# Three attentions and two mixtures of experts: masks by POOL selects, row maxima from wide to narrow, transpositions far ahead, value weights joined

## The chip, the cores and the metric

The kernel runs on all 8 cores of one Trainium2 chip. Two cores share each batch of the input and do the same work on it; nothing passes between cores. The metric is the device time of the slowest core in microseconds. Three runs of the kernel before took 472.39, 458.77 and 472.37 us, the median is 472.37.

## The reference

The input is x, 4 x 512 x 128. Six blocks follow each other, each added to x: a feed-forward block made of a causal latent attention and a mixture of 8 experts, an attention without a mask, the same feed-forward block again, a sparse mixture of attentions, four layers of additive attention with an MLP, and the sparse mixture again. What the change touches:

```
# causal latent attention, 16 heads of 8
scores = einsum('bqhd,bkhd->bhqk', q, k) / sqrt(hd)
scores = where(causal, scores, -1e9)
out = einsum('bhqk,bkhd->bqhd', softmax(scores), v)
# attention without a mask: the same without the where
# sparse mixture, 8 heads e, each with its 64 chosen tokens
Q, K, V = split(einsum('beki,eij->bekj', Xg, Wqkv), 3)
AV = einsum('bekm,bemd->bekd', softmax(masked scores), V) * topk_vals
out[chosen tokens] += einsum('bekj,eji->beki', AV, Wo)
```

The causal mask keeps a key only if it is not behind the query's position. In the mixture the value weights and Wo meet through AV alone, with no nonlinearity between them. It is applied twice with the same weights.

## The kernel before, in words

A core holds 512 tokens as 4 tiles of 128. `attention` (from L347) is called three times: mla1 and mla2 causal, att without a mask. Heads are worked in 8 pairs (p), and four heads, two pairs, make a quad (g). Each engine has its own list of steps; all lists are cut from one table, `timed`: every step has a number, the steps are sorted by it, and each engine runs those that it knows, in this order. Semaphores between them do the rest.

The steps of a pair are these. `turn_max` (L786): TensorE transposes the query parts and the key parts (L781) of the pair into PSUM bank 0. `turn_max_out`: ACT copies them out, first the queries (L597), then the keys in two halves (L603). `max`: TensorE makes scores of a query tile with the keys (L807), and DVE takes the maximum of each row (L714 causal, adding a wide mask; L717 without). There are 8 of these in a pair, 2 heads x 4 tiles. In the causal case tile t needs only 128(t+1) keys, and they come in the order 128, 128, 256, 256, 384, 384, 512, 512. `max_rows`: POOL splits the maxima in three bf16 parts and writes them among the query parts (L533 to L542). `turn_q`: TensorE transposes the query parts again (L781), now with the maxima, into the same bank 0, and DVE copies them to qT (L723). `score`: TensorE makes keys x queries (L827), in the causal case followed by a matmul that adds the mask to the diagonal block (L830), and ACT takes the exponential into probs (L614). `av`: TensorE mixes the values (L842, f32, four heads side by side) for a quad. `av_out`, `o`, `o_out` turn and normalise the output (L619, L851, L729, L732). At the end of a causal attention POOL makes the base "y" (L553, L556) and DVE adds the projection (L748).

Before TensorE writes bank 0 (in `turn_max` and `turn_q`), `wait_x_free` makes it wait until what was last written there has been copied out: ACT's `k_sb` of that pair, or DVE's `q_sb`.

`experts` (L932) starts with eight matmuls that only keep TensorE busy (`keep_clock`, L133), while DVE and POOL normalise and ACT waits. `mosa` (L1183) ends with: the transposed probabilities, copied out by ACT and DVE (L1367, L1470); V^T x probs into a bank (L1618); its copy, half by ACT, half by DVE (L1369, L1475); in the first mixture two small folds for the next block (L1843, L1847); the product with Wo (L1629); scaling (L1376, L1479); the scatter (L1639).

## Time and profile before

| | us |
|---|---|
| three runs | 458.77, 472.37, 472.39 |
| the profiled execution | 458.56 |
| its span, slowest core (core 5) | 456.8 |
| its span, core 0 | 453.3 |
| busy on core 5: TensorE, DVE, ACT, POOL | 414.9, 285.9, 229.8, 121.6 |

The rows below are of core 5. A timeline row gives start, length, engine, line and operation; merged neighbours stand in one row with their count. Two matmul records of an f32 product are its two passes. TensorE's lengths overlap, since its matmuls are pipelined; the distance of starts is the pitch. What stands in square brackets is the idle time of the engine just before, and who ended it.

### The profile page before, as it was taken

To read this page: it belongs to the slowest core of one execution; us is meant where nothing else is said; L and a number is where in the kernel's file an instruction comes from. 1 tells how busy PE (TensorE), PEld (TensorE's weight loads), DVE (VectorE), ACT (ScalarE), POOL (GpSimd) and SP (SyncE) were. 2 spreads that over 40 slices of the span, in tenths; PEclk is the share of its full clock that TensorE was granted. 3 is DMA by queue.
4 is the path that set the end of the run, shared out by engine and by line. 5 is a ranking of instruction groups with operands and counts; after the bars stand their busy time and mean duration, and the time that the engine had idled before them with its cause. 6 is when DMAs were issued, how large, how long until landed. Compare 5 with 4: busy or idle time off the path is not lost.

```text
span 456.8 us, 9097 instructions; the slowest of 8 cores (453.2 to 456.8 us)
## 1 busy us (share of the span) xinstructions
PE 414.9 (91%) x3159; PEld 259.9 (57%) x3159; DVE 285.9 (63%) x1089; ACT 229.8 (50%) x504; POOL 121.6 (27%) x310
## 2 busy tenths in 40 slices
PE   8979888999899998979889999999899999897796
PEld 3545445677333323545445677776687878573275
DVE  5867734338988852867735337954758585828842
ACT  2677763425499864677763334334263636251121
POOL 4221151621011030121141004401535263537000
PEclk9999999999999999999999999999999999989999
DMA  5830000000000000000000962000000000000000
GB/s 118 243 104 3 2 1 0 1 1 2 0 2 0 2 1 1 0 2 2 1 2 6 235 144 80 0 3 1 2 2 0 1 2 0 2 0 1 0 3 24
DMA packets 13949, 11.40 MB, mean 25 GB/s; under 512 B 1288, under 2 KB 12880, under 8 KB 13904
## 3 DMA queue, kind: packets, MB, share of 16 engines
q1 hardware_dynamic: 13216, 10.50, 8.7%
q8 instruction: 25, 0.41, 0.4%
q10 hardware_dynamic: 688, 0.33, 0.3%
q14 instruction: 20, 0.16, 0.1%
HBM read 10.56 MB, written 0.26 MB: 24 GB/s over the span
## 4 chain that ended last, share of the span: by engine, by line
PE 59%; DVE 22%; issue 7%; ACT 6%; POOL 5%; DMA 1%; DVEq 0%; POOLq 0%; ACTq 0%
PE bank L1157 6%; PE bank L842 6%; PE bank L133 5%; PE bank L1142 5%; PE bank L2420 4%; PE bank L781 3%; DVE masked L714 3%; PE bank L827 3%; PE bank L2454 3%; DVE att_rowmax L717 3%; PE bank L807 3%; DVE mosa_work L1419 3%; DVE mosa_best L1417 2%; PE bank L2380 2%; PE bank L1639 2%
## 5 line engine op out<-in xcount | busy, mean ns | idle before, releaser
L714 DVE CUSTOM_DVE_ANT_0 masked<-bank,mask_wide 128x128 bf16<-128x128 f32 (+3 forms) x128 | 57.3, 487 | 23.8 <-PE bank L807 22.9
L133 PE MATMUL bank<-blank 128*128 128x512 bf16 x245 | 64.9, 383 | 4.1 <-DVE mosa_work L1419 3.3
L614 ACT ACTIVATE mla_probs<-bank 128x512 f32<-128x512 f32 (+1 forms) x96 | 48.0, 531 | 24.6 <-PE bank L830 23.3
L717 DVE TENSOR_REDUCE att_rowmax<-bank 128x1 f32<-128x512 f32 x64 | 40.6, 682 | 8.1 <-PE bank L807 8.1
L614 ACT ACTIVATE att_probs<-bank 128x512 f32<-128x512 f32 x64 | 35.1, 616 | 11.2 <-PE bank L827 10.9
L133 PEld LDWEIGHTS bank<-blank 128*128 128x128 bf16 x245 | 22.4, 101 | 26.1 <-DVE mosa_work L1419 7.3
L807 PE MATMUL bank<-attn_kT,mla_qT_max 128*128 128x128 bf16 (+3 forms) x128 | 34.4, 301 | 2.2 <-DVE mla_rowmax L714 1.4
L1157 PEld LDWEIGHTS bank<-expert_w,moe_hidden 128*128 128x128 f32 x256 | 30.6, 192 | 7.8 <-issue 5.7
L827 PE MATMUL bank<-mla_qT,attn_kT 128*128 128x512 bf16 (+3 forms) x128 | 33.5, 300 | 0.0
L1038 ACT ACTIVATE moe_hidden<-bank 128x512 f32<-128x512 f32 x32 | 17.2, 597 | 30.0 <-PE bank L1142 29.9
L1095 DVE SCALAR_TENSOR_TENSOR y<-bank,moe_gates,y 128x128 f32<-128x128 f32 x48 | 13.5, 344 | 29.0 <-PE bank L1157 29.0
L1157 PE MATMUL bank<-expert_w,moe_hidden 128*128 128x128 f32 x256 | 31.0, 276 | 0.4 <-ACT moe_hidden L1038 0.4
L781 PE MATMUL bank<-identb,attn_q_parts 128*128 128x128 bf16 x192 | 18.8, 220 | 13.0 <-POOL attn_q_parts L542 9.9
L1142 PE MATMUL bank<-moe_hT,expert_w 128*128 128x512 f32 x64 | 29.9, 595 | 0.0
L781 PEld LDWEIGHTS bank<-identb,attn_q_parts 128*128 128x128 bf16 x192 | 12.1, 97 | 28.7 <-POOL attn_q_parts L542 19.4
L603 ACT COPY attn_kT<-bank 64x512 bf16<-64x512 bf16 x48 | 27.8, 580 | 0.3
L807 PE MATMUL bank<-attn_kT,att_qT_max 128*128 128x512 bf16 x64 | 23.7, 381 | 1.9 <-DVE att_rowmax L717 1.4
L827 PE MATMUL bank<-att_qT,attn_kT 128*128 128x512 bf16 x64 | 23.9, 383 | 1.1 <-ACT att_probs L614 0.8
L830 PE MATMUL bank<-mask_kq,identb 128*128 128x128 bf16 x128 | 24.5, 219 | 0.0
L533 POOL CAST mla_nm_hi<-mla_rowmax 128x8 bf16<-128x8 f32 x16 | 3.0, 190 | 79.5 <-DVE mla_rowmax L714 79.5
L842 PE MATMUL bank<-mla_probs,attn_v_ones 128*32 128x512 f32 (+3 forms) x256 | 21.8, 441 | 0.0
L2420 PE MATMUL bank<-add_hT,add_w 128*128 128x256 f32 x64 | 17.3, 418 | 0.7 <-ACT add_hT L2153 0.7
(406 smaller groups left out, 861.3 us busy)
## 6 DMA issues: line engine op xcount, KB each, us to landing
mosa_w_qkv<-in_L_ffn_Wqkv SPq DMA_DIRECT2D x1, 1536.0 KB
expert_w<-in_L_ffn_w SPq DMA_DIRECT2D x1, 1024.0 KB, 9.1
add_wp<-in_L_attn_Wp SPq DMA_DIRECT2D x4, 256.0 KB, 6.5
add_w<-in_L_attn_W SPq DMA_DIRECT2D x4, 256.0 KB, 8.5
add_w<-in_L_attn_W SPq DMA_DIRECT2D x1, 1024.0 KB, 14.9
mosa_w_out<-in_L_ffn_Wo SPq DMA_DIRECT2D x1, 512.0 KB
add_wqk<-in_L_attn_Wq SPq DMA_DIRECT2D x1, 512.0 KB, 6.0
add_wqk<-in_L_attn_Wk SPq DMA_DIRECT2D x1, 512.0 KB, 6.8
```

Source lines behind the costliest of these rows:

```text
L133: pe.matmul(bank[:, :], k.blank[:, 0:P], k.blank[:, :], start=True, stop=True)
L603: ins = act.copy(kT[own, p % KEY_BUFS, i - 1, :], TK[own, :])
L614: act.activation(probs[:, g % 2, 2 * (p % 2) + j, at[kt]:at[kt] + w], S2[n % 3][:, 0:w], ACT.Exp).then_inc(probs_sb.sem, 1)
L714: dve.tensor_tensor_reduce(k.masked[:, n % 4, 0:keys(t)], S1[n % 3][:, 0:keys(t)], k.mask_wide[:, N - keys(t):N], 1.0, NEG, ALU.add, ALU.m ...
L717: dve.tensor_reduce(row, S1[n % 3][:, 0:keys(t)], AX.X, ALU.max).then_inc(max_read.sem, 1)
L781: ins = pe.transpose(dst[:, P * t:P * t + P], parts[:, t, 2 * p:2 * p + 2, :].rearrange("p h s -> p (h s)"), k.identb[:, :])
L807: ins = pe.matmul(S1[n % 3][:, 0:keys(t)], qT_max[:, p % QUERY_BUFS, P * t:P * t + P], kT[:, p % KEY_BUFS, j, 0:keys(t)], start=True, stop ...
L827: ins = pe.matmul(out[:, col:col + w], kT[:, p % KEY_BUFS, j, P * kt:P * kt + P], qT[:, buf, p % 2, q_from(kt):N], start=True, stop=not ca ...
L842: ins = pe.matmul(AV[32 * j:32 * j + 32, q_from(kt):N], v_ones[:, kt, 4 * g + j, :], probs[:, g % 2, j, at[kt]:at[kt] + w], start=kt == ke ...
L1142: ins = pe.matmul(hid_bank(e, c)[:, :], w1[:, e, P * c:P * c + P], hT[:, :], start=True, stop=True)
L1157: ins = pe.matmul(dst, hidden[:, e % 2, c, P * t:P * t + P], w2[:, e, c, :], start=c == 0, stop=c == CH - 1)
L2420: pe.matmul(UP[n % len(UP)][:, 0:HN], w.w1[:, i, P * c:P * c + P], hT2[:, HN * h:HN * h + HN], start=True, stop=True).then_inc(hid_ps.sem, 1)
```

## The change

In the causal attentions the mask matmuls (L830) and their mask are gone. ACT exponentiates the unmasked diagonal blocks, and POOL then puts zeros above the diagonal of each (`select`), and the mixtures wait for the selects instead of the exponentials. The maxima of a pair are taken from 512 keys down to 128. POOL writes the three parts straight among the query parts, in four steps instead of six. In all three attentions `turn_max` gets other numbers in the table, about nine earlier, and there are six buffers of turned queries (before 3) and of keys (before 5). In the mixtures the value weights are multiplied with Wo ahead of time, in the experts' stages: transposed in the first, multiplied in the second, each copied out by ACT; the mixture then mixes joined values and needs no product with Wo.

```diff
-KEY_BUFS = 5
-QUERY_BUFS = 3
+KEY_BUFS = 6
+QUERY_BUFS = 6
...
+        def max_tile(i):
+
+            return NT - 1 - i if causal else i
...
-            timed.append((max(first - 10.3, -2 + 4.5 * p), ("turn_max", p)))
-            timed += [(max(first - 9.3, -1 + 4.5 * p) + 0.8 * i, ("turn_max_out", p, i)) for i in range(3)]
-            timed += [(first + 2 * t + j, ("max", p, t, j)) for t in range(NT) for j in range(2)]
+            timed.append((max(first - 19.2, -2 + 3.6 * p), ("turn_max", p)))
+            timed += [(max(first - 18.2, -1 + 3.6 * p) + 0.8 * i, ("turn_max_out", p, i)) for i in range(3)]
+            timed += [(first + 2 * i + j, ("max", p, i, j)) for i in range(NT) for j in range(2)]
             timed += [(first + 7.1, ("max_rows", p)), (first + 10.9, ("turn_q", p)), (first + 11.9, ("turn_q_out", p))]
             timed += [(first + START + r * 8 / R, ("score", p, r)) for r in range(R)]
+            timed += [(first + START + (r + 1) * 8 / R, ("select", p, r)) for r in range(R)]
...
-            timed += [(e + (1.5 if final else 2.3), ("av", g, kt)) for e, kt in zip(ends, key_order)]
+            behind = 2.0 if final and causal else 1.5 if final else 3.0 if causal else 2.3
+            timed += [(e + behind, ("av", g, kt)) for e, kt in zip(ends, key_order)]
...
-                    pool.tensor_copy(nm_hi[:, hs, :], rowmax[:, hs, :]).then_inc(max_part.sem, 1)
+                    pool.tensor_copy(rows(0), rowmax[:, hs, :]).then_inc(max_part.sem, 1)
...
+                def select_step(b, p, r):
...
+                    pool.wait_ge(probs_sb.sem, probs_sb(b, n + 1))
+                    pool.affine_select(out=own, in_=own, compare_op=ALU.is_ge, fill=0.0, base=0,
+                                       pattern=[[0, len(kts)], [1, P]], channel_multiplier=-1).then_inc(causal_sb.sem, 1)
...
-                                        qT[:, buf, p % 2, q_from(kt):N], start=True, stop=not causal)
-                        if causal:
-                            ins = pe.matmul(out[:, col:col + P], k.identb[:, :], k.mask_kq[:, :],
-                                            start=False, stop=True)
+                                        qT[:, buf, p % 2, q_from(kt):N], start=True, stop=True)
...
-                    pe.wait_ge(probs_sb.sem, probs_sb(b, R * (2 * g + 1) + done + 1))
+                    ready = causal_sb if causal else probs_sb
+                    pe.wait_ge(ready.sem, ready(b, R * (2 * g + 1) + done + 1))
...
+def turn_values(pe, k, banks):
+
+    for g in range(2):
+        for i in range(VALUE_GROUP):
+            ins = pe.transpose(banks[g][:, D * i:D * i + D], k.w_qkv[:, VALUE_GROUP * g + i, 2 * D:3 * D], k.ident[:, :])
+        ins.then_inc(k.values_ps, 1)
...
+def join_values(pe, k, banks):
...
+            ins = pe.matmul(banks[g][:, D * i:D * i + D], k.w_vT[:, e, :], k.w_out[:, e, :], start=True, stop=True)
...
-                keep_clock(pe, k, bank[7], 8)
+                if name == "moe1":
+                    turn_values(pe, k, VALUES)
+                else:
+                    join_values(pe, k, VALUES)
...
-                for i in range(PAIRS):
-                    for e2 in range(2):
-                        rows = slice(MK * e2, MK * e2 + MK)
-                        ins = pe.matmul(AVT[e2][:, MK * i:MK * i + MK], v[rows, i, :], probsT[rows, i, :],
-                                        start=True, stop=True)
...
-                if make_rot:
-                    fold_rows(pe, k, SCORES[0], 3)
-                pe.wait_ge(s_asb, 2)
...
-                    ins = pe.matmul(PRE[h][half, at:at + D], avT[:, e % 2, i, :], w_out[:, e, :], start=True, stop=True)
+                    ins = pe.matmul(PRE[h][half, at:at + D], probsT[half, i, :], v[half, i, :], start=True, stop=True)
...
+                if make_rot:
+                    fold_rows(pe, k, SCORES[0], 3)
+                    keep_clock(pe, k, bank[6], 1)
+                else:
+                    keep_clock(pe, k, bank[6], 3)
```

How the table moves the work is seen on TensorE in the opening of the first causal attention. L781 (L793 in the change) transposes query parts and key parts, L807 (L819) makes scores for the maxima, L133 fills. Before, behind the opening's eight fillers:

```order
L807 MATMUL bank<-attn_kT,mla_qT_max 128x128 x2
L807 MATMUL bank<-attn_kT,mla_qT_max 128x256
L781 MATMUL bank<-identb,attn_q_parts 128x128 x4
L781 MATMUL bank<-identb,attn_k_parts 128x128 x4
L807 MATMUL bank<-attn_kT,mla_qT_max 128x256
L807 MATMUL bank<-attn_kT,mla_qT_max 128x384 x2
L807 MATMUL bank<-attn_kT,mla_qT_max 128x512 x2
L781 MATMUL bank<-identb,attn_q_parts 128x128 x4
L781 MATMUL bank<-identb,attn_k_parts 128x128 x4
L807 MATMUL bank<-attn_kT,mla_qT_max 128x128 x2
L807 MATMUL bank<-attn_kT,mla_qT_max 128x256
L133 MATMUL bank<-blank 128x512 x4
```

The next row is the first `turn_q`, query parts alone. In the change, from behind the transpositions of pair 1 to that `turn_q`:

```order
L819 MATMUL bank<-attn_kT,mla_qT_max 128x384 x2
L819 MATMUL bank<-attn_kT,mla_qT_max 128x256 x2
L793 MATMUL bank<-identb,attn_q_parts 128x128 x4
L793 MATMUL bank<-identb,attn_k_parts 128x128 x4
L819 MATMUL bank<-attn_kT,mla_qT_max 128x128 x2
L819 MATMUL bank<-attn_kT,mla_qT_max 128x512
L793 MATMUL bank<-identb,attn_q_parts 128x128 x4
L793 MATMUL bank<-identb,attn_k_parts 128x128 x4
L819 MATMUL bank<-attn_kT,mla_qT_max 128x512
L819 MATMUL bank<-attn_kT,mla_qT_max 128x384
L133 MATMUL bank<-blank 128x512 x4
L793 MATMUL bank<-identb,attn_q_parts 128x128 x4
```

Three transpositions for maxima (pairs 1, 2 and 3) stand ahead of the first `turn_q`, where there were two.

On ACT, the steps of one pair behind the opening. Before:

```order
L614 ACTIVATE mla_probs<-bank 128x512
L597 COPY mla_qT_max<-bank 128x512
L614 ACTIVATE mla_probs<-bank 128x512
L603 COPY attn_kT<-bank 64x512 x2
L614 ACTIVATE mla_probs<-bank 128x512 x2
L614 ACTIVATE mla_probs<-bank 128x256 x2
```

In the change:

```order
L626 ACTIVATE mla_probs<-bank 128x512
L609 COPY mla_qT_max<-bank 128x512
L615 COPY attn_kT<-bank 64x512
L626 ACTIVATE mla_probs<-bank 128x512
L615 COPY attn_kT<-bank 64x512
L626 ACTIVATE mla_probs<-bank 128x512 x2
L626 ACTIVATE mla_probs<-bank 128x256 x2
```

The first key copy stands ahead of the second exponential, the second one still behind it.

On POOL, one pair of the causal loop in the change; before, it held the six steps L533 to L542 and nothing else:

```order
L536 CAST attn_q_parts<-mla_rowmax 128x2x4
L538 TENSOR_TENSOR mla_nm_rest<-mla_rowmax,attn_q_parts 128x8
L540 CAST attn_q_parts<-mla_nm_rest 128x2x4
L542 TENSOR_TENSOR attn_q_parts<-mla_nm_rest,attn_q_parts 128x2x4
L553 AFFINE_SELECT mla_probs<-mla_probs 128x128 x2
L553 AFFINE_SELECT mla_probs<-mla_probs 128x2x128 x2
L553 AFFINE_SELECT mla_probs<-mla_probs 128x128 x2
```

The selects are of the pair before, and the base "y" stands behind the last of them.

## Rows read from the trace of the kernel before

**Rows 1.** Cores: span from first to last instruction, mean granted TensorE clock

```profile
core 0: 453.3 us, clock 0.999
...
core 5: 456.8 us, clock 0.996
```

**Rows 2.** Busy time by engine from first to last turn_q, mla1; granted clock

```profile
23.37:63.14 39.77, 33.82 (x333) 18.90 (x334) 27.23 (x117) 28.40 (x58) 7.69 (x42) 1.00 0.09 26
```

**Rows 3.** TensorE's timeline, transpositions of query parts in mla1

```profile
20.91 0.38 PE L781 MATMUL bank<-identb,attn_q_parts 128*128 128x128 bf16 x4 [0.29 <-ACT attn_kT L603]
...
23.37 0.40 PE L781 MATMUL bank<-identb,attn_q_parts 128*128 128x128 bf16 x4 [0.29 <-POOL attn_q_parts L542]
...
28.69 0.40 PE L781 MATMUL bank<-identb,attn_q_parts 128*128 128x128 bf16 x4 [1.15 <-POOL attn_q_parts L542]
...
30.06 0.40 PE L781 MATMUL bank<-identb,attn_q_parts 128*128 128x128 bf16 x4 [0.21 <-DVE mla_qT L723]
...
57.54 0.40 PE L781 MATMUL bank<-identb,attn_q_parts 128*128 128x128 bf16 x4 [0.16 <-POOL attn_q_parts L542]
...
63.14 0.40 PE L781 MATMUL bank<-identb,attn_q_parts 128*128 128x128 bf16 x4 [1.02 <-POOL attn_q_parts L542]
```

**Rows 4.** POOL's timeline at the end of mla1

```profile
61.82 0.19 POOL L533 CAST mla_nm_hi<-mla_rowmax 128x8 bf16<-128x8 f32 x1 [4.33 <-DVE mla_rowmax L714]
...
63.17 0.54 POOL L551 TENSOR_SCALAR w_qkv_in<-w_qkv_in 128x128 f32<-128x128 f32 x1
...
64.82 3.13 POOL L556 TENSOR_SCALAR y<-x,mla_mv,mla_scale 128x128 f32<-128x128 f32 x4
```

**Rows 5.** TensorE's timeline, opening of the first experts

```profile
73.82 1.89 PE L133 MATMUL bank<-blank 128*128 128x512 bf16 x8
75.59 0.44 PE L1129 MATMUL bank<-ident,moe_h 128*128 128x128 f32 x2
```

**Rows 6.** Groups by shape, DVE maxima, 35.17 to 46.8: busy us, mean ns | idle before

```profile
L714 DVE CUSTOM_DVE_ANT_0 masked<-bank,mask_wide 128x512 bf16<-128x512 f32 x4 | 2.6, 685 | 1.0 <-PE bank L807 1.0
L714 DVE CUSTOM_DVE_ANT_0 masked<-bank,mask_wide 128x384 bf16<-128x384 f32 x4 | 2.1, 551 | 0.0
L714 DVE CUSTOM_DVE_ANT_0 masked<-bank,mask_wide 128x256 bf16<-128x256 f32 x4 | 1.7, 424 | 2.6 <-PE bank L807 2.5
...
L714 DVE CUSTOM_DVE_ANT_0 masked<-bank,mask_wide 128x128 bf16<-128x128 f32 x4 | 1.1, 288 | 0.1
```

**Rows 7.** ACT's timeline, one turn_max copied out in mla1

```profile
31.48 0.58 ACT L597 COPY mla_qT_max<-bank 128x512 bf16<-128x512 bf16 x1
31.95 0.62 ACT L614 ACTIVATE mla_probs<-bank 128x512 f32<-128x512 f32 x1
32.44 0.58 ACT L603 COPY attn_kT<-bank 64x512 bf16<-64x512 bf16 x1
```

**Rows 8.** POOL's timeline, two selects of masks in the opening

```profile
10.08 0.29 POOL L274 TENSOR_SCALAR_AFFINE_SELECT mask_wide<-mask_wide 128x128 f32<-128x128 f32 x1
10.33 0.29 POOL L276 TENSOR_SCALAR_AFFINE_SELECT mask_kq<-mask_kq 128x128 bf16<-128x128 bf16 x1
```

**Rows 9.** DVE's timeline, the last addition of mla1

```profile
72.36 0.80 DVE L748 TENSOR_TENSOR y<-bank,y 128x256 f32<-128x256 f32 x2 [1.79 <-PE bank L880]
```

**Rows 10.** Timelines at the end of the first mixture and of the last

```profile
316.91 0.63 ACT L1376 ACTIVATE mosa_pre<-bank,mosa_inverse 128x128 f32<-128x128 f32 x2 [0.27 <-PE bank L1629]
...
318.02 3.84 PE L1639 MATMUL bank<-mosa_pre,mosa_scatter 128*128 128x128 f32 x32
...
446.23 1.11 PE L1618 MATMUL bank<-mosa_probsT,mosa_v 64*128 64x64 f32 x16
...
447.86 1.09 PE L1629 MATMUL bank<-mosa_w_out,mosa_avT 128*64 128x128 f32 x16 [0.52 <-DVE mosa_avT L1475]
```

**Rows 11.** TensorE's timeline, the same twelve records on core 5, then core 0

```profile
401.60 4.44 PE L2420 MATMUL bank<-add_hT,add_w 128*128 128x256 f32 x12
...
399.76 2.81 PE L2420 MATMUL bank<-add_hT,add_w 128*128 128x256 f32 x12
```

## What I predict, before the changed kernel ran

> **What bounds the kernel now.** I read the list of cores first. The slowest core's span is 456.8 us, an undisturbed one's 453.3 [rows 1]. I sum against the profiled execution's 458.56 us. It lies beside the lowest of the three runs shown (458.77); their median, 472.37, is 13.8 above it. Two per cent, about what a measurement can tell from no change, is 9.2 us.
>
> Next the busy times between the first and the last transposition of the query parts in the first causal attention: seven pairs of heads in 39.77 us, 5.68 a pair. TensorE is busy 33.8, DVE 27.2, ACT 28.4 and POOL 7.7 [rows 2]. No engine is full. So a loop of waits sets the pace, not a sum, and I looked for that loop in the timelines.
>
> TensorE's two kinds of transposition (L781) share PSUM bank 0. "turn_max" of a pair fills it until ACT has copied queries and keys out; "turn_q" fills it until DVE has copied it. In the opening, turn_max of pair 2 starts at 20.91 and turn_q of pair 0 at 23.37, 2.46 later [rows 3]; the three ACT copies lie between. Turn_q of pair 1 is at 28.69, so the step from 0 to 1 is 5.32. The last step, with no turn_max in it, is 63.14 - 57.54 = 5.60 [rows 3]; between them the same timeline has turn_q at 34.01, 40.05, 45.96 and 52.00. Behind a turn_q DVE reads one more maximum and copies qT, and only then is the bank free: turn_max of pair 4 starts at 30.06, 1.37 behind turn_q [rows 3]. POOL's six steps for the max rows begin at 61.82 [rows 4] and turn_q starts at 63.14, right behind them: 1.3 us. That is today's loop: turn_q, DVE copy, scores, two 512-wide max reads, POOL, turn_q.
>
> **Part by part, causal attentions (twice).** (a) The mask matmuls (L830, 128 wide, eight a pair) are gone. Eight 512-wide fillers took 1.77 us to the next start [rows 5], 0.22 each; a quarter as wide is 0.055, so 0.44 us of TensorE a pair. TensorE idled about 0.85 us a pair, so this alone saves little. What it does is let the two other edits pay.
>
> (b) Maxima wide to narrow. Behind the qT copy DVE now has 256, 256, 128 and 128 columns instead of 384, 384, 512 and 512. With mean durations of 0.42, 0.29, 0.55 and 0.69 [rows 6], of which successive reads overlap 0.07, that is 1.1 us instead of 2.2. POOL has four steps instead of six, about 1.05 instead of 1.3. The read just ahead of the copy is 384 wide instead of 256, +0.13: turn_q to the freed bank becomes 1.37 [rows 3] + 0.13 = 1.5. A step without turn_max is then 1.5 + 1.1 reads + 0.3 of matmul-to-read latency and bank waits + 0.2 + 1.05 on POOL + 0.05 = about 4.2; where 512- and 384-wide mixtures (1.0 us each) stand in TensorE's row, 4.9. I take 4.9, 4.65, 4.9 for the three such steps, against 5.54 and 5.60 now.
>
> (c) Turn_max far ahead. The order on TensorE shows turn_max of pair 3 now ahead of turn_q of pair 0. Each of these waits for the three copies of the one before in bank 0. So the first turn_q comes one link of 2.46 us later: 23.37 + 2.46 = 25.8. This is a cost that the six buffers cannot remove, as it is the one PSUM bank that is waited for. DVE and POOL have been done for 2 us by then.
>
> (d) In a step that has a turn_max, ACT now does exp, query copy, key copy, exp, key copy before the bank is free. By the starts in its rows an exp takes 0.49 and the query copy 0.47 [rows 7]; for a key copy I take 0.58, the same copy's length: 0.49 + 0.47 + 0.58 + 0.49 + 0.58 = 2.6 us. The loop is 1.5 (bank free) + 0.45 (the turn, 0.38 for each four [rows 3], overlapping) + 0.11 (a max matmul, half of a 512-wide one) + 0.42 (from a score to its exponential, my estimate from two scores of 0.22) + 2.6 = 5.1 us, longer than the 4.2 through POOL. With mixtures or the turning of the output in the way: 5.4 and 5.3. So steps 0 to 4: 5.1, 5.1, 5.4, 5.3 (now 5.32, 5.32, 6.04, 5.91), then 4.9, 4.65, 4.9 (now 6.04, 5.54, 5.60). Sum 35.4, now 39.77: 4.4 less. The late start gives 2.5 back: 1.9 us gained at the last turn_q.
>
> (e) The selects. The two selects of 128 columns in the opening took 0.29 each with 0.25 between starts [rows 8]. Per pair: four of one block at 0.27, two of two blocks at about 0.4, 1.9 us; with the max rows 3.0 of some 5, so hidden in the steady part. They are not hidden at the end: the last mixture waits for the last select, +0.4. The "y" base of POOL stands behind them: in the first attention 63.17 to 67.95 [rows 4], 4.8 us that now starts after the last select, while the final DVE addition at 72.36 [rows 9], 9.2 behind the last turn_q, needs it. The last exp ends about 4.9 after turn_q (six exps behind scores that start at 1.0, one mixture of 1.0 ahead of the last two), the last select 0.4 later. 5.3 + 4.8 = 10.1 against 9.2 + 0.35 = 9.6, when the projection is ready: +0.5 in the first attention, 0 in the second, which has no 0.54 us weight scaling there. As bounds for a block on POOL I take 0.25 (the pitch) and 0.78 (3.13/4, the one-input scaling of 128x128 [rows 4]); the select's own row is nearest.
> The Trainium skill (GPSIMD Engine Reference, Elementwise — side-by-side cycle accounting) says that data-dependent branching costs POOL about 12 cycles an element; for a select done so, an estimate by that page is 1.3 us a block, and POOL would be the bound. The select's row speaks against it.
>
> Net: first causal attention -1.9 + 0.35 + 0.5 = -1.05, second -1.9 + 0.35 = -1.55.
>
> **Attention without a mask.** Same table, so its first turn_q also gets the extra link. Its reads take 0.6 each, so most of the link hides: I count +0.7 at the start. One turn_max (0.45) leaves the steps that TensorE fills: net +0.2, between -1 and +1.5.
>
> **Mixtures.** The AV^T round trip falls out of the chain. In the last mixture L1618 starts at 446.23, L1629 at 447.86, with the copy between [rows 10]. Eight matmuls of the same width take L1618's place, so everything behind moves by 447.86 - 446.23 = 1.63 us; the filler matmuls (0.65) still fit below the scaling. In the first mixture the row fold (1.08 us) now stands behind these matmuls, and ACT takes its rows before it scales "pre". ACT's scaling started at 316.91 and L1639 at 318.02 [rows 10]. Now ACT starts at about 316.6 and is done at 317.2: 0.75 gained, not 1.9. Sum -2.4.
>
> **Experts.** Eight transpositions replace eight fillers [rows 5] in the first: shorter, and what follows at 75.59 waits for DVE anyway. ACT's two copies (0.59 each) are over by then. In the second, eight f32 products of 128 columns stand for the fillers; sixteen such products took under 0.24 each at L1639 [rows 10], the fillers 0.22, and ACT's second copy ends just as hT is due: +0.1.
>
> **Sum:** -1.05 - 1.55 + 0.2 - 2.4 + 0.1 = -4.7, so 453.9; I say 454.
>
> **Rivals.** *Faster:* the bank-0 wait binds less than I think and the steps run at the engines' sums: DVE's reads and copies 3.9, TensorE's 33.8/7 less the masks about 4.4, ACT 4.5 with its copies; say 4.5. For: the engines are free enough. Against: the waits are semaphores in the queue order. 7 x 4.5 = 31.5 instead of 35.4, twice: 454 - 8 = 446.
> *No gain:* steps without turn_max stay at 5.4, since mixtures now wait for selects that stand behind the next max rows in POOL's queue. 3 x 0.6 twice gives 457.5. For: POOL's order has it so; against: ACT's exps are done a step earlier.
> *Slower:* POOL becomes the bound. A block then costs 0.78 while DVE works, not 0.27. 8 x 0.78 + 1.05 = 7.3 a pair, 7 x 7.3 = 51 instead of 39.8, +11 and the late start +2.5, twice, less the mixtures: about 483. It decides from 0.5 a block, where POOL's sum passes 5.1.
> *The clock:* the granted clock was 1.00 through the causal loop [rows 2]. With transpositions and then 0.9 us idle in place of fillers, it might fall as the experts begin. Twelve f32 matmul records took 4.44 us at half clock on core 5 and 2.81 on core 0 [rows 11]; one such stretch costs 1.6, two 3.3: 455.6 to 457. In the causal loop TensorE idled 0.85 a pair and kept it.
> By the Trainium skill (TensorE: Matmul & The Clock Gate, Part 4: PE-mode transpose) a transposition does not count as TensorE being busy; by that rule this rival is what happens. The trace shows the full clock with eight to twelve transpositions a pair, always among matmuls.
>
> **Chances.** My forecast 0.50, faster rival 0.20, no gain 0.17, clock 0.08, slower 0.05. My case with its bounds (select 0.25 to 0.4, the mask-free attention -1 to +1.5, steps 0.2 off each) gives 449 to 459. The range takes in the faster rival, 446, and at the top 456 + 13.8 = 469.8, as a median of runs may lie where the one shown lies. Faster by over 2% (under 449.4): the faster rival and a little of mine, 0.24. Slower: 0.05. Within: 0.71.
>
> **What would show it.** First turn_q near 25.8 with ACT's key copy as releaser; steps with a turn_max at 5.1 to 5.4, the later ones at 4.65 to 4.9; no TensorE wait for POOL's selects but at the end; POOL's "y" behind the last select; mixtures 1.6 and 0.75 shorter from the probsT copy to L1639's successor. Wrong if selects take over 0.5 a block, or if the first turn_q stays at 23.4.

## The result, and the profile after

The change is slower, not faster. Its runs gave 461.58 to 475.47 us with a median of 474.02, the kernel before 458.77 to 472.39 with a median of 472.23. The ratio is 1.0069, with a 95% interval of 1.0039 to 1.0098. I had forecast 454 between 446 and 470. The ratio comes from the runs in which every core was granted over 0.97 of the clock, 461.6 to 462.3 us for the change and 457.7 to 459.4 for the kernel before over all rounds; I call such runs, and such cores of other runs, undisturbed, since in the rest the cores of a die stand at about 0.95 or lower, whatever the kernel. In the profiled execution of the change, 474.02 us, I leave out cores 4 and 5.

```profile
core 0: 460.4 us, clock 0.989
core 1: 455.4 us, clock 0.996
...
core 5: 472.3 us, clock 0.929
...
core 7: 457.7 us, clock 0.985
```

This list answers to [rows 1], where six of the eight cores had 0.999 or 1.000 and 453.2 to 453.7. Two things are to be seen: the best core is 2.1 us longer than an undisturbed core before, and not one core kept the full clock. So the loss has at least two parts, the work and the clock, and I split it by stage. Core 0 of before and core 1 of the change have no half-clock stretch ahead of the additive blocks. A stage ends where the next begins: at the first transposition of query parts (M0), at a turn_q, or at the first statistics of the next block. All in us; the last column is what I had forecast as the change of the stage:

```
                              before   change    forecast change
start to M0                    13.97    13.29    0
M0 to first turn_q              7.58    10.14    +2.46
seven steps of turn_q          39.78    37.19    -4.4 (to 35.35)
last turn_q to first experts   10.18    11.03    +0.85
first experts                  33.89    33.89    0
attention without a mask       73.65    75.77    +0.2
second causal attention        62.65    63.59    -1.55
second experts                 33.83    33.84    +0.1
first mixture                  45.03    44.15    -0.75
additive blocks                86.05    87.55    0
last mixture (of the span)     46.69    44.96    -1.63
```

Without the 1.5 us in the additive blocks, which are the same code and hold a half-clock stretch at 401 to 405, the change is at 453.9 against 453.3. At full clock it is 0.6 longer, where I had it 4.7 shorter. The 0.68 less ahead of M0 is nothing that I can put down to the change: in the profiled executions of all these kernels M0 lies between 13.0 and 14.6 us on the cores that start early. Behind M0 the change is 1.3 longer.

There is a second kind of start, which I had overlooked. On some cores of every kernel M0 comes at 15.5 to 16.7 us: on cores 5 and 6 of the kernel before (15.80, 16.69) and on cores 0, 2 and 6 of the change (16.68, 16.70, 16.51). TensorE runs at about half its pace there. The same eight records on core 0 of the change, then on core 1:

```profile
9.80 3.78 PE L783 MATMUL bank<-w_mla,mla_xT 128*128 128x256 f32 x8
...
8.22 1.99 PE L783 MATMUL bank<-w_mla,mla_xT 128*128 128x256 f32 x8 [0.27 <-DVE w_mla L328]
```

The mean clock in the list of cores doesn't always show it: at 8 to 12 us the granted clock reads 1.00 on core 0 of the change and 0.50 on core 6 of the kernel before. It comes with and without the change, but it is in the spans of the slowest cores.

TensorE's timeline of the change on core 1 answers to [rows 3]. L793 is what L781 was.

```profile
16.18 0.38 PE L793 MATMUL bank<-identb,attn_q_parts 128*128 128x128 bf16 x4
18.62 0.38 PE L793 MATMUL bank<-identb,attn_q_parts 128*128 128x128 bf16 x4 [0.33 <-ACT attn_kT L615]
20.97 0.40 PE L793 MATMUL bank<-identb,attn_q_parts 128*128 128x128 bf16 x4 [1.33 <-ACT attn_kT L615]
23.43 0.38 PE L793 MATMUL bank<-identb,attn_q_parts 128*128 128x128 bf16 x4 [0.59 <-ACT attn_kT L615]
...
28.74 0.38 PE L793 MATMUL bank<-identb,attn_q_parts 128*128 128x128 bf16 x4 [1.24 <-ACT attn_kT L615]
30.28 0.40 PE L793 MATMUL bank<-identb,attn_q_parts 128*128 128x128 bf16 x4 [0.67 <-DVE mla_qT L735]
...
34.05 0.38 PE L793 MATMUL bank<-identb,attn_q_parts 128*128 128x128 bf16 x4 [1.23 <-ACT attn_kT L615]
```

The first turn_q, at 23.43, is one link of 2.46 behind the last turn_max of the opening and 10.14 behind M0 (13.29). The turn_q at 28.74 and at 34.05 each wait 1.2 us for ACT's key copy. ACT, in one such step:

```profile
31.27 0.60 ACT L626 ACTIVATE mla_probs<-bank 128x512 f32<-128x512 f32 x1 [1.00 <-PE bank L839]
31.76 0.58 ACT L609 COPY mla_qT_max<-bank 128x512 bf16<-128x512 bf16 x1
32.22 0.59 ACT L615 COPY attn_kT<-bank 64x512 bf16<-64x512 bf16 x1
32.70 0.60 ACT L626 ACTIVATE mla_probs<-bank 128x512 f32<-128x512 f32 x1
33.33 0.58 ACT L615 COPY attn_kT<-bank 64x512 bf16<-64x512 bf16 x1
```

This is the chain that I had priced at 2.6 us; from 31.27 to the end at 33.91 it takes 2.64. POOL's rows were ready at 33.18, 0.87 before turn_q started.

The end of the first attention, POOL and DVE, answers to [rows 4, 9]:

```profile
65.26 0.57 POOL L553 TENSOR_SCALAR_AFFINE_SELECT mla_probs<-mla_probs 128x128 f32<-128x128 f32 x2 [0.73 <-ACT mla_probs L626]
...
67.56 3.13 POOL L568 TENSOR_SCALAR y<-x,mla_mv,mla_scale 128x128 f32<-128x128 f32 x4
...
70.73 0.76 DVE L760 TENSOR_TENSOR y<-bank,y 128x256 f32<-128x256 f32 x2 [2.34 <-POOL y L568]
```

DVE's last addition now waits for POOL's base, which begins when the last select is done. A select took 0.29, a pair of blocks 0.41.

The clock. Windows of core 0 of the change: the stretch, busy time of TensorE, its weight loads, DVE, ACT and POOL, granted clock, DMA.

```profile
20.00:24.00 4.00, 2.22 (x18) 1.00 (x15) 3.62 (x18) 2.99 (x6) 0.47 (x3) 1.00 0.69 205
24.00:28.00 4.00, 3.65 (x19) 2.12 (x20) 1.18 (x4) 1.94 (x4) 0.40 (x2) 0.57 1.07 359
28.00:34.00 6.00, 3.71 (x31) 1.95 (x29) 4.27 (x18) 3.71 (x8) 1.78 (x7) 1.00 0.10 29
34.00:38.00 4.00, 3.42 (x18) 2.01 (x19) 2.50 (x13) 2.47 (x6) 1.80 (x8) 0.60 0.00 0
```

The four us ahead of the first fall have TensorE busy for 2.22, the least of these; core 0 of before, in the four us from 18 to 22 around its first turn_q, has 3.02. But little work does not always bring the fall. Core 1 of the change was busy for less and kept the full clock:

```profile
17.00:21.00 4.00, 1.87 (x15) 0.90 (x16) 3.24 (x16) 3.10 (x6) 0.77 (x4) 1.00 0.91 278
21.00:25.00 4.00, 2.52 (x21) 1.31 (x22) 2.17 (x8) 1.64 (x3) 0.10 (x1) 1.00 0.96 304
```

In this execution cores 0, 2, 6 and 7 of the change have two such stretches between 21 and 39 us, cores 3, 6 and 7 one between 198 and 210 in the second causal attention, and all cores but 4 and 5 one between 401 and 411. Over the undisturbed cores of all runs the mean clock was 0.9895 (56 cores), before 0.9982 (362 cores). The mean of their spans is 458.45 against 454.74: 3.7 more. Behind M0 1.3 of them are there at full clock; the rest is the clock's and, by an unknown part, that of late starts.

By stages, core 0 of the change (460.4) is 3.6 longer than core 5 of before (456.8), the slowest core there. Of these 1.3 are work, 1.4 are the two stretches in the opening (0.6 ahead of the first turn_q, 0.8 in the steps behind it), and 0.9 are its later start. Each of the two has a stretch in the additive blocks.

### The profile page after: what moved, and what is told of

It reads as the page before. It is cut to its first block, busy times and chain, and to the rows that moved or that the text cites. A ratio compares the mean times of both kernels' runs of the same rounds, so it can differ in the third digit from the quotient of the medians.

```text
span 472.3 us, 8801 instructions; the slowest of 8 cores (455.4 to 472.3 us)
## 1 busy us (share of the span) xinstructions
PE 424.7 (90%) x3005; PEld 258.3 (55%) x3005; DVE 287.2 (61%) x1087; ACT 231.7 (49%) x506; POOL 145.0 (31%) x356
## 4 chain that ended last, share of the span: by engine, by line
PE 60%; DVE 17%; ACT 12%; issue 4%; POOL 3%; DMA 1%; POOLq 1%; DVEq 0%; ACTq 0%
PE bank L852 8%; PE bank L1203 6%; PE bank L1188 6%; PE bank L793 5%; PE bank L133 4%; PE bank L819 4%; PE bank L839 4%; ACT attn_kT L615 4%; PE bank L2456 3%; PE bank L2490 3%; DVE mosa_work L1463 3%; DVE mosa_best L1461 2%; ACT mla_probs L626 2%; PE bank L2416 2%; PE bank L1675 2%
## 5 line engine op out<-in xcount | busy, mean ns | idle before, releaser
L726 DVE CUSTOM_DVE_ANT_0 masked<-bank,mask_wide 128x512 bf16<-128x512 f32 (+3 forms) x128 | 57.5, 487 | 28.5 <-PE bank L819 27.7
L133 PE MATMUL bank<-blank 128*128 128x512 bf16 x227 | 62.8, 394 | 4.1 <-DVE mosa_work L1463 3.3
L626 ACT ACTIVATE mla_probs<-bank 128x512 f32<-128x512 f32 (+1 forms) x96 | 46.8, 530 | 28.1 <-PE bank L839 27.5
L819 PE MATMUL bank<-attn_kT,mla_qT_max 128*128 128x512 bf16 (+3 forms) x128 | 38.4, 327 | 1.2 <-DVE mla_rowmax L726 0.9
L1203 PEld LDWEIGHTS bank<-expert_w,moe_hidden 128*128 128x128 f32 x256 | 33.6, 207 | 8.2 <-issue 6.7
L793 PE MATMUL bank<-identb,attn_q_parts 128*128 128x128 bf16 x192 | 20.4, 234 | 17.9 <-ACT attn_kT L615 11.3
L553 POOL TENSOR_SCALAR_AFFINE_SELECT mla_probs<-mla_probs 128x128 f32<-128x128 f32 (+1 forms) x96 | 30.2, 330 | 18.2 <-ACT mla_probs L626 17.1
L133 PEld LDWEIGHTS bank<-blank 128*128 128x128 bf16 x227 | 21.1, 103 | 25.9 <-issue 7.6
L1203 PE MATMUL bank<-expert_w,moe_hidden 128*128 128x128 f32 x256 | 33.8, 292 | 0.2 <-ACT moe_hidden L1081 0.2
L1188 PE MATMUL bank<-moe_hT,expert_w 128*128 128x512 f32 x64 | 33.1, 649 | 0.0
L793 PEld LDWEIGHTS bank<-identb,attn_q_parts 128*128 128x128 bf16 x192 | 13.6, 103 | 31.4 <-POOL attn_q_parts L542 10.4
L819 PE MATMUL bank<-attn_kT,att_qT_max 128*128 128x512 bf16 x64 | 26.2, 423 | 0.7 <-DVE att_rowmax L729 0.6
L852 PE MATMUL bank<-mla_probs,attn_v_ones 128*32 128x512 f32 (+3 forms) x256 | 23.9, 475 | 0.9 <-POOL mla_probs L553 0.9
L819 PEld LDWEIGHTS bank<-attn_kT,mla_qT_max 128*128 128x128 bf16 x128 | 12.8, 103 | 19.4 <-DVE mla_rowmax L726 10.7
```

What stands on the lines that cost most here:

```text
L133: pe.matmul(bank[:, :], k.blank[:, 0:P], k.blank[:, :], start=True, stop=True)
L553: pool.affine_select(out=own, in_=own, compare_op=ALU.is_ge, fill=0.0, base=0, pattern=[[0, len(kts)], [1, P]], channel_multiplier=-1).the ...
L626: act.activation(probs[:, g % 2, 2 * (p % 2) + j, at[kt]:at[kt] + w], S2[n % 3][:, 0:w], ACT.Exp).then_inc(probs_sb.sem, 1)
L726: dve.tensor_tensor_reduce(k.masked[:, n % 4, 0:keys(t)], S1[n % 3][:, 0:keys(t)], k.mask_wide[:, N - keys(t):N], 1.0, NEG, ALU.add, ALU.m ...
L793: ins = pe.transpose(dst[:, P * t:P * t + P], parts[:, t, 2 * p:2 * p + 2, :].rearrange("p h s -> p (h s)"), k.identb[:, :])
L819: ins = pe.matmul(S1[n % 3][:, 0:keys(t)], qT_max[:, p % QUERY_BUFS, P * t:P * t + P], kT[:, p % KEY_BUFS, j, 0:keys(t)], start=True, stop ...
```

## The experiments

Theory A: bank 0 is handed round through ACT's copies. One turn_max more ahead of the first turn_q costs a link and the steps do not get it back. Theory B: POOL's selects or the new order make the steps long. Theory C: where TensorE waits more, its granted clock falls more often. Spans "at full clock" are those of a core without a stretch, or with its extra time taken out by the stage table.

**The old numbers of turn_max.**

```diff
-            timed.append((max(first - 19.2, -2 + 3.6 * p), ("turn_max", p)))
-            timed += [(max(first - 18.2, -1 + 3.6 * p) + 0.8 * i, ("turn_max_out", p, i)) for i in range(3)]
+            timed.append((max(first - 10.3, -2 + 4.5 * p), ("turn_max", p)))
+            timed += [(max(first - 9.3, -1 + 4.5 * p) + 0.8 * i, ("turn_max_out", p, i)) for i in range(3)]
```

> The change with the table numbers of turn_max and its copies of the kernel before; everything else of the change stays, the six buffers too. Theory A (bank 0 is handed round through ACT's copies, so one turn_max more ahead of the first turn_q costs one link and nothing is won for it): in an undisturbed core the first turn_q starts 7.6 us behind the first turn_max in the causal attentions instead of 10.1, the mask-free attention gets its 1.9 us back, and without the half-clock stretches of the opening the slowest core gains more than these: 450 to 454 us. Rival B (the selects and the wide-to-narrow order made the steps long, the numbers only moved a wait): first turn_q at 7.6, but steps 0.3 to 0.4 longer each, time within 1.5 us of the change's 461.6.

Measured: ratio to before 0.9937 (0.9913 to 0.9960), undisturbed runs 454.9 to 456.8. First turn_q 8.07 behind M0, steps 37.54, mask-free attention 73.47. A holds, B falls: the seven steps together are only 0.35 longer than with the far turn_max, and that is all the far turn_max had won for its 2.07 us. Two of my numbers missed: the first turn_q comes 0.5 later than the 7.6 of the kernel before, since the wide scores come first, and the time lies 1 to 3 us above the 450 to 454 that I expected; the mean clock of the undisturbed cores was 0.992 still.

**The joined value weights alone, on the kernel before.** The hunks of the experts and the mixture only.

> The kernel before with the joined value weights and the shorter mixtures alone; attentions untouched. Theory: undisturbed cores 2.6 us shorter than before (first mixture 0.87, last 1.69, as the change's trace has them), so 450.7 us of span; the time 455 to 456.5 if a core still meets the half-clock stretch in the additive blocks. Rival (the exchange of the eight fillers for transpositions and products lets the clock fall as the experts begin): a half-clock stretch inside the first experts, +1.6 or more there.

Measured: ratio to before 0.9981 (0.9968 to 0.9994). First mixture 44.16, everything ahead of it as before, so the mixtures give the 2.6 us at full clock. Most of it is lost again: the time, 457.6 to 458.1, is above the 455 to 456.5 that I expected, and the mean span of the undisturbed cores is 453.7 against 454.7. The mean clock is 0.9946, and cores have stretches in the first experts (76 to 81, 35.1 instead of 33.9), the additive blocks (397 to 402) or the last mixture (428 to 432). The rival was right on some cores, at 1.2 and not 1.6.

**ACT's key copies ahead of the second exponential, in the change.**

```diff
-            timed += [(max(first - 18.2, -1 + 3.6 * p) + 0.8 * i, ("turn_max_out", p, i)) for i in range(3)]
+            timed += [(max(first - 18.2, -1 + 3.6 * p) + 0.6 * i, ("turn_max_out", p, i)) for i in range(3)]
```

> The change with ACT's three copies of a turn_max 0.6 apart in the table instead of 0.8: both key copies stand ahead of the second exponential of the step, not only the first. Theory A (the steps are paced by the second key copy, which is released 1.2 us after POOL's rows were ready): the five steps with a turn_max each lose one exponential, 0.5 to 0.6 us, down to 4.7 to 5.2; twice in the causal attentions and a little less in the mask-free one: 5 to 7 us off an undisturbed core's 455.4. Rival B (POOL's selects and DVE's reads pace the steps, ACT only seems to): unchanged within 0.5 us.

Measured at full clock: steps 4.80, 4.80, 6.04, 5.31, 5.40, 4.75, 5.20 against the change's 5.31, 5.31, 5.73, 5.64, 5.28, 4.73, 5.19. TensorE's timeline on core 0:

```profile
28.09 0.38 PE L793 MATMUL bank<-identb,attn_q_parts 128*128 128x128 bf16 x4 [0.72 <-ACT attn_kT L615]
...
32.89 0.38 PE L793 MATMUL bank<-identb,attn_q_parts 128*128 128x128 bf16 x4 [0.73 <-ACT attn_kT L615]
```

Two steps lose the 0.5 that A says, the next is 0.3 longer, the fourth 0.3 shorter; the mask-free attention does not move. So 0.9 us in each causal attention, 1.8 and not the 5 to 7 in all. That the mixtures in TensorE's row are what holds the other steps is my reading, not shown here. No gain in time, 462.1 and 463.0 us: the mean span of the undisturbed cores is 1.3 shorter (457.1), at a mean clock of 0.9883.

**All three copies ahead of the first exponential, in the change** (`first - 18.9 + 0.25 * i`).

> The change with all three of ACT's copies of a turn_max ahead of the first exponential of the step. Theory A: the bank is free two exponentials earlier, so the step is then paced by the max rows through POOL, at about 4.5 to 4.9 us, unless TensorE's scores wait for their banks because the exponentials are late: between 0 and 2 us better than with only both key copies ahead of the second exponential. Rival: the late exponentials hold the three score banks and the steps are as long as in the change, 5.3.

Measured: steps 35.68, 0.6 better than the run above and 1.5 better than the change; mask-free attention 75.92. The one undisturbed run took 461.61; the clock fell to 0.9845 in the mean, the lowest of all kernels. Of the 3.0 that the steps of both causal attentions gained, the mean span keeps 0.9 (457.5 against 458.45), and the slowest core nothing.

**Masks by matmul, no selects, in the change.**

> The change with the diagonal masks added by TensorE again (eight 128-wide matmuls a pair) and no selects on POOL; maxima wide to narrow, far turn_max, joined values stay. Theory A (the steps are a chain through ACT's copies, TensorE has 1.2 us of idle time in them): steps with a turn_max stay 5.3 to 5.8, those that TensorE fills grow by up to 0.44; the tail from the last turn_q to the experts goes back from 11.03 to 10.2, since neither a last select nor POOL's base is late. Span of a core at full clock within 1 us of the change's 453.9, so the selects themselves bring nothing and cost nothing. Theory C (TensorE is granted half its clock more often when it does less): fewer half-clock stretches than the change's 2.8 a core, mostly those of the causal attentions gone. Rival to C: the stretches are the same in number, and belong to the shifted timetable or the mixtures.

Measured: steps 5.37, 5.37, 6.17, 5.59, 5.72, 4.62, 5.37, together 38.21, 1.0 more than in the change; last turn_q to experts 10.18, as before. So with the far turn_max the selects win 1.0 in the steps and lose 0.85 at the end of the first attention, 0.6 at the end of the second (10.38 against 9.78): 0.2 and 0.4 gained, next to nothing. The one undisturbed run took 462.25. Clock 0.9918, with stretches at 21 to 26 and 195 to 200 still there, so they do not need the selects.

**POOL's base in the gaps of the last four pairs, in the change.** Four steps in the table instead of a block behind the last select.

```diff
+            if causal and p >= PAIRS - NT:
+                timed.append((first + 6.0, ("base", p - PAIRS + NT)))
```

> The change with POOL's base y made in four single steps between the max rows and the selects of the last four pairs, instead of behind the last select. Theory (the final addition of a causal attention waits for POOL's base, which stands behind the last select): the stretch from the last turn_q to the experts falls from 11.03 to about 10.55, in both causal attentions, 1.0 us in all, and the loop of steps stays 37.2, as POOL has over 1.2 us free in each. Rival (the selects themselves end last there): the tail stays at 11.0.

Measured: 10.52 instead of 11.03 in the first attention, 10.12 instead of 10.38 in the second, so 0.8 and not 1.0; steps 37.2 as in the change. The time shows no gain (461.9 and 463.9). The last addition waits for TensorE again:

```profile
70.55 0.80 DVE L763 TENSOR_TENSOR y<-bank,y 128x256 f32<-128x256 f32 x2 [1.79 <-PE bank L893]
```

**Fillers in the opening, in the change.** 18 `keep_clock` matmuls into bank 3.

```diff
+                    if 1 <= p <= 4:
+                        keep_clock(pe, k, bank[3], (0, 1, 5, 2, 3)[p])
                     wait_x_free(pe, x_was)
                     turn(TQ, q_parts, p)
```

(and two and five more ahead of the first two turn_q.)

> The change with 18 more filler matmuls on TensorE in the places where it idles in the first 30 us of each attention: ahead of the turn_max of pairs 1 to 4 and of the first two turn_q, all in a bank that nothing else uses yet. No other work changes. Theory C (the granted clock falls behind stretches in which TensorE is idle much): the half-clock stretches at 21 to 38 us and 193 to 209 us, which the change's cores show, are gone, 2.8 a core become about 1.5, and the slowest core gains 2 us or more; the fillers themselves cost under 0.5 us. Rival (the stretches come with the chip and the moment, not with what TensorE does): as many stretches as the change, and the time 0 to 1 us longer for the fillers.

Measured: no stretch at 21 to 39 and none between 194 and 206 on any of the six undisturbed cores of the profiled run (four us windows of core 5, as above):

```profile
24.00:28.00 4.00, 3.60 (x25) 1.79 (x25) 1.95 (x7) 1.77 (x4) 0.24 (x2) 1.00 1.04 337
34.00:38.00 4.00, 2.69 (x25) 1.38 (x25) 2.79 (x13) 3.47 (x7) 1.54 (x7) 1.00 0.00 0
194.00:198.00 4.00, 3.50 (x23) 1.62 (x22) 3.41 (x14) 2.22 (x4) 0.00 (x0) 1.00 0.00 0
```

The mean clock is 0.9948 instead of 0.9895, which bears C out for the opening: what TensorE does there decides whether the stretches can come. Which core meets one without the fillers stays open, as core 1 of the change shows. But the fillers cost 0.6 at each causal opening and 1.9 in the mask-free attention, where I had allowed 0.5 in all, so the spans are not shorter (460.6 in the mean, 458.45 in the change). No whole run of it was undisturbed, so its time can't be compared; the kernel before had none in the same round either.

**Wide to narrow alone, on the kernel before.**

> The kernel before with the maxima of a pair taken from 512 keys down to 128, and nothing else. Theory (the steps without a turn_max are the loop turn_q, copy, reads, POOL, turn_q, and the reads behind the copy are 1.1 us shorter): those steps fall from 5.5 to 5.6 to about 4.8 to 5.0, steps with a turn_max from 5.3 to 5.2; the loop of seven steps 39.8 to about 38; the first turn_q 0.5 us later behind the first turn_max (8.07 against 7.58, as the wide reads come first). In all about 1.3 us less for each causal attention, 450.7 us of span at full clock. Rival (TensorE with its mask matmuls fills the steps): 39.8 stays within 0.5.

Measured: first turn_q 8.07 behind M0, steps 5.24, 5.23, 5.72, 5.46, 5.72, 4.98, 4.58, together 36.92, against 39.78. The whole of the first causal attention is 2.3 shorter, the second 1.9. I had expected 1.3 each. The one undisturbed run gave 453.6. The steps lose 2.86, more than the 2.59 that they lose in the whole change, without a select and without a far turn_max.

**Wide to narrow and the joined weights.**

> The kernel before with two parts of the change, the maxima from wide to narrow and the joined value weights; masks by matmul, old buffers, old numbers of turn_max, POOL's six steps. Theory (the parts add; the selects and the far turn_max are what took the gain back): at full clock 453.3 - 2.3 - 1.9 - 2.6 = 446.5 to 447 us of span, half-clock stretches about as many as with the join alone, 1.5 a core, so the time 451 to 453. Rival (the selects were part of the gain): over 454.

Measured: ratio to before 0.9883 (0.9839 to 0.9927), 452.24, 452.25 and 452.27 us in three of the four undisturbed runs and 455.4 in the fourth. The fourth is over the 451 to 453 that I expected. The stages are those of the two parts. In the list of cores, core 3 has the full clock and the expected span:

```profile
core 3: 446.6 us, clock 1.000
```

It beats both kernels, the one before by 1.2%.

**With the fillers of experts and mixtures back.**

```diff
+                keep_clock(pe, k, bank[7], 8)
                 if name == "moe1":
                     turn_values(pe, k, VALUES)
```

> The same with the filler matmuls that the change took out of the experts and the first mixture put back: eight ahead of the transpositions and of the products, three behind the first mixture. Theory C (a half-clock stretch follows where TensorE does less): the stretches at 76 to 81 us in the first experts vanish, those of the additive blocks and the last mixture may stay; 0.3 to 1 us less than without the fillers, and the experts are not longer than 33.9 at full clock by more than 0.3. Rival: stretches as before, and the experts 0.5 longer for the fillers.

Measured: C holds for the stretches, and I missed the price. The first experts take 34.9 instead of 33.9, the second 35.4 instead of 33.8. No core has more than one stretch (without them 19 of 54 had two or more), and the undisturbed ones of the profiled run have none in the experts. One window each of core 2, without the fillers and with them:

```profile
73.00:77.00 4.00, 4.00 (x8) 1.70 (x8) 2.62 (x21) 2.10 (x4) 0.00 (x0) 0.57 0.00 0
```

```profile
73.00:77.00 4.00, 3.19 (x25) 2.63 (x24) 0.96 (x4) 1.88 (x5) 0.81 (x2) 1.00 0.00 0
```

At full clock it costs 2.6 to win 1.2 on some cores. The mean span of the undisturbed cores is 451.4 against 449.0 without the fillers. No whole run was undisturbed, so the ratio on record, 1.032, does not compare like with like.

**The copies 0.2 apart, on the best version.** `max(first - 9.3 + 0.2 * i, -1 + 4.5 * p + 0.8 * i)`.

> Narrow maxima and joined weights with ACT's three copies of a turn_max 0.2 apart in the table, so that both key copies stand ahead of the second exponential. Theory A (in steps with a turn_max the second key copy is what turn_q waits for): the steps of 5.2 fall to 4.7 or 4.8 and those of 5.46 a little, 1 to 2 us less for each causal attention, 449 to 451 us. Rival (with the mask matmuls TensorE fills these steps, or the next link is POOL's six steps): under 0.5 us for each.

Measured: ratio to before 0.9956 (0.9938 to 0.9974), 455.5 to 457.5 us, steps 4.75, 6.28, 5.25, 6.99, 5.25, 5.47, 4.58, in all 38.57 against 36.92. The theory is wrong: each causal attention gets 1.65 longer, and the mask-free one 0.4. The first step loses its 0.5, and then the mixtures wait for the exponential that the copies held up:

```profile
31.48 1.06 PE L848 MATMUL bank<-mla_probs,attn_v_ones 128*32 128x512 f32 x8 [1.21 <-ACT mla_probs L620]
```

**Both edits together.**

> Both of the last two edits together. Theory: the gains add, 448.5 to 450.5 us. Rival C: with shorter steps TensorE is waited for in other places and the clock falls there, so that the time is as without the copies' edit.

Measured: steps 38.57, experts 34.9 and 35.4: there are no gains to add, only the two losses, 452.4 us of span at least. No whole run was undisturbed.

**POOL's four steps on the best version.**

> Narrow maxima and joined weights, with POOL's four steps for the max rows in place of six; masks by matmul, old numbers of turn_max. Theory: where turn_q waits for POOL's rows, each step is 0.2 to 0.25 us shorter, that is in four or five of the seven: 0.9 us less for each causal attention and 0 to 1 in the mask-free one, 450.5 to 451.5 us. Rival: TensorE's mixtures take the place, under 0.3 us in all.

Measured: steps 36.76 against 36.92, the last one alone 0.17 shorter, the stretch from the last turn_q to the experts 0.17 longer (10.46 against 10.29), the mask-free attention 0.17 shorter. The one undisturbed run gave 452.57, no difference. The rival was right: the rows of POOL bind in one step of seven.

**The far turn_max on the best version.** The change's two lines and its six buffers.

> Narrow maxima and joined weights, with the change's numbers of turn_max and its six buffers, nothing else. Theory A: the first turn_q 2.07 later behind the first turn_max in each of the three attentions (10.1 against 8.07 in the causal ones), and little won back: 1.5 to 2 us longer for each causal attention, 2.3 for the mask-free one, 452 to 453 us of span at full clock against 446.5. Theory C: TensorE then waits in the opening, and the half-clock stretches at 21 to 26 and 195 to 200 us are there again, two or more a core, so the time is 457 to 460. Rival: the stretches of the opening belong to the selects and stay away, 454 to 456.

Measured: ratio to before 1.0068 (1.0042 to 1.0094), 461.5 to 463.4 us, over the 457 to 460 of theory C. First turn_q 10.13 behind M0; steps 5.37, 5.67, 6.49, 5.78, 4.64, 4.95, 4.58, together 37.48, so 0.56 more and not less; mask-free attention 75.77. That is 2.6, 2.6 and 2.1 us at full clock, 7.4 in all where I expected 5.5 to 6.5. The clock of the cores:

```profile
core 6: 454.9 us, clock 0.996
core 7: 460.1 us, clock 0.989
```

Core 7, four us windows in the first and the second causal attention:

```profile
24.00:28.00 4.00, 3.70 (x19) 2.15 (x20) 1.18 (x4) 1.89 (x4) 0.52 (x3) 0.57 1.03 335
198.00:202.00 4.00, 3.30 (x15) 1.77 (x16) 1.35 (x6) 2.27 (x5) 0.90 (x5) 0.57 0.00 0
```

The rival falls: the far turn_max brings both losses without a select, 9.6 us in time (452.3 to 461.9), of which 7.4 are there at full clock.

**The change with old turn_max and old mixture numbers.**

```diff
-            behind = 2.0 if final and causal else 1.5 if final else 3.0 if causal else 2.3
+            behind = 1.5 if final else 2.3
```

> The change with the kernel before's numbers for turn_max and for the mixtures; selects, four POOL steps, narrow maxima and joined weights stay. Theory: the selects hold the mixtures up, so with the old numbers TensorE waits for POOL ahead of them and the loop is 0.5 to 1.5 us longer than with the later numbers (37.54), the tail no shorter than 10.9. Rival: the later numbers alone were what made steps of 6.0 out of 5.7; then the loop falls to about 36.9 and the selects cost only their tail, 0.7 each.

Measured: ratio to before 1.0015 (0.9994 to 1.0035). As the theory has it, the steps take 38.44 against 37.54 with the later numbers, and 36.76 without selects; the stretch from the last turn_q to the experts takes 11.19 against 10.46 without selects. TensorE's groups of lines between first and last turn_q on core 7 (times, mean ns, idle time before them and who ended it), then the same of the best version on core 3:

```profile
L852 PE MATMUL bank<-mla_probs,attn_v_ones 128*32 128x512 f32 (+3 forms) x96 | 8.3, 442 | 3.4 <-POOL mla_probs L553 3.4
```

```profile
L848 PE MATMUL bank<-mla_probs,attn_v_ones 128*32 128x512 f32 (+3 forms) x96 | 8.3, 442 | 0.1
```

The mixtures wait 3.4 us for selects. With the change's later numbers the steps are 0.9 us shorter.

## Why the prediction was wrong, by its steps

At full clock the forecast of -4.7 misses the +1.3 behind M0 by 6.0: 1.9 in the first causal attention, 2.5 in the second, 1.9 in the mask-free one, and 0.3 the other way in mixtures and experts. The step that failed is the trade of (c) against (b) and (d): I set 4.4 us won in the seven steps against the extra link, and the steps gave 2.6 in the first attention, 2.2 in the second and lost 1.0 in the mask-free one.

The parts add up too. At full clock wide-to-narrow gives 2.3 + 1.9 = 4.2, the joined weights 2.6, the selects with their later mixtures and POOL's four steps take 1.4 + 1.1 and give 0.2 in the mask-free attention (the change with old turn_max against the best version), the far turn_max takes 1.73 + 1.74 + 2.3 (change against old turn_max). That is -4.2 - 2.6 + 2.3 + 5.8 = +1.3, and with -0.68 for the start on the two cores compared it is the measured +0.6.

- **(a), mask matmuls cost little by themselves: right.** Where the far turn_max stands, replacing them by selects takes 1.0 out of seven steps, and the end of the attention gives 0.85 or 0.6 back. "It lets the two other edits pay" is wrong: wide-to-narrow pays with the masks in place, and the far turn_max does not pay without them. TensorE, with the mask matmuls in its row, waits 4.4 us in the seven steps of the best version, 7.3 in the change.
- **(b), wide to narrow: the mechanism right, the size of the steps off.** I had 4.9, 4.65, 4.9 for the last three steps; the change has 5.28, 4.73, 5.19. The small one fits. Alone it brings 5.72, 4.98, 4.58.
- **(c), one more link: right, 2.56 for 2.46** (0.49 of it come from the wide scores first, 2.07 from the link). What failed is what I set against it: 4.4 us from the steps, as if the far turn_max had earned part of them. It gives 0.35 of them in the change, and lengthens them by 0.56 where the masks stay.
- **(d), the steps with a turn_max: the term most undersized.** Their chain was priced at 5.1 and measured 5.31: ACT's part was right (2.64 for 2.6), and so were the turn to the score (0.57) and the score to its exponential (0.42); the 0.14 from the end of the last key copy to the next turn_q I had left out, and the rest is rounding. The steps with mixtures, 5.4 and 5.3 in my sum, were 5.73 and 5.64: a mixture of f32 matmuls, 1.06 us, stands ahead of the turn_max there. In all 37.19 for 35.35, 1.8 short in each causal attention, 1.1 of it in these four steps and 0.7 in the three of (b). I then took the first attention's 39.78 for both, while the second starts from 39.4 (one step 5.55, not 5.91): 0.4 more.
- **(e), selects: 0.29 for my 0.27, and the tail right in the first attention**, 0.35 + 0.5 = 0.85, with the 0.5 shown by the run with the early base. In the second I had 0 for the base; the addition waits for POOL there too (0.3). That selects are hidden in the steady part is true only with the later numbers of the mixtures; I read past these numbers in the change. A select took 0.29 a block in the trace, so the 1.3 that I had worked out from the price of data-dependent branching in the Trainium skill (GPSIMD Engine Reference, Elementwise — side-by-side cycle accounting) is not what a select costs.
- **Attention without a mask: wrong.** +0.2 forecast, +2.1 measured. The first turn_q is 0.9 later (I had 0.7); the steps with a turn_max became longer, not shorter: 6.35, 6.66 and 6.77 in place of 5.87, 5.98 and 6.26, and of the others one lost 0.44 and one 0.18. The extra link is only partly hidden by the long reads, and nothing in the steps pays for it.
- **Mixtures, experts: right**, 0.87 and 1.7 for 0.75 and 1.63, and 0 for 0.1.
- **The clock: chance far too low.** I gave it 0.08 and one place, the first experts. There it comes only on some cores (35.1 instead of 33.9, in the runs with the join). The place that decided was the opening of the attentions, where the extra link lets TensorE wait. Of the 3.6 us between core 0 of the change and core 5 of before, the two stretches in this opening are 1.4, more than the 1.3 of work. I had written "in the causal loop TensorE idled 0.85 a pair and kept it", a sentence on the loop before, and did not ask what the opening would be with the edit in it. A page of the Trainium skill (TensorE: Matmul & The Clock Gate, Part 4: PE-mode transpose) says that a transposition doesn't count as being busy in the way a matmul does; the runs agree in so far as the stretch in the first experts went when eight fillers stood beside the transpositions, but they don't part transpositions from waiting.

What stays open: why stretches in the additive blocks (397 to 410) and the last mixture (428 to 438), whose code did not change up to there, come on more cores once the mixtures are joined. No run was aimed at them. Open too is why some cores start late, and why one core's clock falls in the opening and another's, which waits as much, does not.

## What to carry to other kernels

A table that moves a producer "far ahead" moves it past everything that shares its PSUM bank, and buffers behind the bank don't help: count the holders of the bank in the prologue, where nothing is there to cover the wait, and how often the prologue comes. Test the parts of a joint edit alone: here the two small ones, wide to narrow and joined weights, were worth 1.2%, and the far turn_max, two changed lines and some buffers, took it all back. And a wait added to TensorE can be paid twice, by the wait and by the clock that falls behind it; look at the granted clock of each core, and at where each core's work starts, not at the mean.

## What the runs showed of the hardware

A stretch at half clock, which shows as a granted clock of 0.57 to 0.60 over a window of four us, cost 0.6 to 0.8 us in a loop of waits, 1.2 in the experts, and 1.5 to 1.7 in the additive blocks and the last mixture. In the loop TensorE is busy for 3.4 to 3.7 of four us even at half clock, in the other places, where I read it, for all four, so the price depends on how much of the place TensorE bounds. A late start at half pace costs about 2 to 3 us on some cores of every kernel.

Fillers took the stretches away where they were placed. And yet the two kernels with eight fillers back in each experts block had no undisturbed run in 14, where in the same round the kernel before had 7 of 13 and the best version 4 of 8. That the fillers are the cause is not shown.

Stages repeat to a few hundredths of a us over cores and kernels when no stretch falls in them, so a difference of 0.2 us in a stage can be read from one trace, while the time of the slowest core needs a ratio over many runs.
